# A pre-norm attention and quantised-FFN layer on one core: running maxima eight heads ahead, Wo and its loads in halves, border buffers moved, the last tile in halves

## The diff under test

- Maxima run eight heads (two whole steps) ahead instead of seven, so the transpose of the next step's maxima stands at place 2 of a step's 12 places instead of place 5, and VectorE's low part after maximum 3 instead of 9.
- Wo is loaded and split in 16 half chunks at steps 1 to 18, instead of 8 whole chunks at steps 6 to 8, 14 to 16, 22 and 23; the FFN weights come in 16 halves at steps 17 to 31 and behind, instead of eight whole chunks at steps 1 to 4.
- The first two attention outputs are loaded in quarters at steps 21 to 28, the inverse sums of tile 0 at step 26 and of tile 1 at step 30.
- `osh1`, `osl1`, `xr`, `y`, `yth`, `ytl0` now lie where the Q tiles lie, not `pt`; `yth` and `ytl` are double. The loads of x, of tile 2's output and inverses stand in step 31.
- Tile 15 is transposed inside tile 14's FFN product; its own FFN product, result and store are done in two halves.

```diff
-TURN_AT = 5
+TURN_AT = 2
-AHEAD = 7
+AHEAD = 8
-WO_STEPS = (6, 7, 8, 14, 15, 16, 22, 23)
+HALVES = 2 * CK
...
+        osh1, osl1 = sb("osh1", [P, CK, P], F32R), sb("osl1", [P, CK, P], F32R)
+        xr = sb("xr", [P, 2, D])
+        yth0, ytl0 = sb("yth0", [P, CK, P], F32R), sb("ytl0", [P, CK, P], F32R)
+        y, yth1 = sb("y", [P, D]), sb("yth1", [P, CK, P], F32R)
...
-        EARLY = {4: 0, 5: 7, 6: 14, 7: 21}
+        EARLY = {4: 0, 5: 8, 6: 16, 7: 24}
...
-                if s in (1, 2, 3, 4):
-                    for c in (2 * s - 2, 2 * s - 1):
-                        sp.dma_start(wi[:, c, :].bitcast(F32), wi_d[:, c, :]).then_inc(wi_in, 16)
-                if s + 1 in WO_STEPS:
-                    load_wo(WO_STEPS.index(s + 1))
-                if s == STEPS - 6:
-                    load_o(0)
-                    load_o(1)
+                if 1 <= s <= HALVES:
+                    load_wo(s - 1)
+                if s > HALVES:
+                    load_wi(s - HALVES - 1)
+                if 21 <= s < 29:
+                    load_o((s - 21) // 4, (s - 21) % 4)
+                if s == 26:
                     load_inv(0)
+                if s == STEPS - 2:
+                    load_inv(1)
+                if s == STEPS - 1:
+                    load_x2(0)
+                    load_x2(1)
+                    for part in range(4):
+                        load_o(2, part)
+                    load_inv(2)
...
             def ffn(t):
...
+                for halves in ((0, 1),) if t < TILES - 1 else ((0,), (1,)):
+                    for c in range(CK):
+                        for low, a in enumerate((yth[t % 2], ytl[t % 2])):
+                            for n in halves:
+                                last = pe.matmul(p_ff[:, n, :], a[:, c, :], wi[:, c, n * S:(n + 1) * S],
+                                                 start=(c == 0 and low == 0), stop=(c == CK - 1 and low == 1))
+                        if t == TILES - 2 and c == 5:
+                            turn_y(t + 1)
+                    last.then_inc(ff_done, 1)
...
-            for kb in range(4):
-                values(STEPS - 1, kb)
-                out_proj(0, 4 + kb)
+            values(STEPS - 1, 0)
+            out_proj(0, 4)
+            values(STEPS - 1, 1)
+            out_proj(0, 5)
+            values(STEPS - 1, 2)
+            values(STEPS - 1, 3)
+            out_proj(0, 6)
             for part in range(2):
                 totals(STEPS - 1, part)
+            out_proj(0, 7)
...
             def attend(s):
                 first = 4 * (4 * s + AHEAD)
                 for i in range(16):
                     if first + i < 4 * HEADS_ALL:
                         maximum(first + i)
-                    if i == 9 and s + 1 < STEPS:
+                    if i == 3 and s + 1 < STEPS:
                         max_low(s + 1)
...
+                    if i == 9 and 0 <= s - 3 < HALVES:
+                        wo_low(s - 3)
...
             for t in range(TILES):
                 if t + 1 < TILES:
                     norm(t + 1)
+                if t == TILES - 2:
+                    t_low(t + 1)
                 result(t)
-                if t + 1 < TILES:
+                if t + 1 < TILES - 1:
                     t_low(t + 1)
```

More of the change, by code:

```diff
@@ L99, in layer @@
         sums = sb("sums", [P, S])
-        xt0 = sb("xt0", [P, 2 * CK, S], F32R)
-        qst = [xt0[:, 4 * i:4 * i + 4, :] for i in range(4)]
         with ExitStack() as stage:
             sb = tensors(stage)
+            xt0 = sb("xt0", [P, 2 * CK, S], F32R)
+            qst = [xt0[:, 4 * i:4 * i + 4, :] for i in range(4)]
             wqh, wql = sb("wqh", [P, CK, D], F32R), sb("wql", [P, CK, D], F32R)
@@ L122, in layer @@
             kpos_raw = sb("kpos_raw", [P, S])
+        sb = tensors(ctx)
+        osh1, osl1 = sb("osh1", [P, CK, P], F32R), sb("osl1", [P, CK, P], F32R)
+        xr = sb("xr", [P, 2, D])
+        yth0, ytl0 = sb("yth0", [P, CK, P], F32R), sb("ytl0", [P, CK, P], F32R)
+        y, yth1 = sb("y", [P, D]), sb("yth1", [P, CK, P], F32R)
         sb = tensors(ctx, "right")
@@ L140, in layer @@
             sb = tensors(stage)
[L141 to L144, removed]
+            ytl1 = sb("ytl1", [P, CK, P], F32R)
             yo = sb("yo", [P, 2, D])
@@ L150, in layer @@
         osh, osl = (osh0, osh1), (osl0, osl1)
+        yth, ytl = (yth0, yth1), (ytl0, ytl1)
         p_s = ctx.enter_context(nc.psum_tensor("p_s", [P, 3, S], F32))
@@ L189, in layer @@
         o_out, inv_out = sem("o_out"), sem("inv_out")
-        wo_in = [sem(f"wo_in{i}") for i in range(2)]
+        wo_in = [sem(f"wo_in{i}") for i in range(4)]
         wo_hi, wo_lo, wi_in = sem("wo_hi"), sem("wo_lo"), sem("wi_in")
@@ L234, in turned_max, with wo_half @@
             return p_st[:, (TURN_AT if s > 0 else 2) % 3, 0:P]
+        def wo_half(w, h):
+            return w[:, h // 2 % (2 if w is ob else CK), S * (h % 2):S * (h % 2) + S]
         def flat(ap):
@@ L308, in store_o, with load_wo, load_wi @@
                 sp.dma_start(o_d[P * g:P * g + P, b * S:(b + 1) * S], o_st[:, :]).then_inc(o_out, 16)
-            def load_wo(c):
-                at_least(sp, wo_lo, c - 1)
-                sp.dma_start(ob[:, c % 2, :], wo_v[:, c, :]).then_inc(wo_in[c % 2], 16)
+            def load_wo(h):
+                at_least(sp, wo_lo, h - 3)
+                sp.dma_start(wo_half(ob, h), wo_v[:, h // 2, S * (h % 2):S * (h % 2) + S]).then_inc(wo_in[h % 4], 16)
+            def load_wi(h):
+                at = (slice(None), h // 2, slice(S * (h % 2), S * (h % 2) + S))
+                sp.dma_start(wi[at].bitcast(F32), wi_d[at]).then_inc(wi_in, 16)
             def attend(s):
@@ L323, in attend @@
                 if s % GROUPS == 6 and b >= 0:
-                    sp.wait_ge(inv_done, 4 * b + 4)
+                    sp.wait_ge(inv_done, 16 * b + 16)
                     sp.dma_start(inv_d[b, :, :], sums[:, :]).then_inc(inv_out, 16)
@@ L344, in load_x2, with load_o @@
                 sp.dma_start(xr[:, t % 2, :], x_rows[t * P:(t + 1) * P, :]).then_inc(xr_in[t % 2], 16)
-            def load_o(t):
+            def load_o(t, part):
                 if t < 2:
-                    sp.wait_ge(wo_lo, CK)
+                    sp.wait_ge(wo_lo, HALVES)
                 sp.wait_ge(o_out, 16 * GROUPS * (t // TPB + 1))
                 at_least(sp, o_lo, t - 1)
-                sp.dma_start(ob[:, t % 2, :].rearrange("p (g q) -> p g q", g=GROUPS),
-                             o_v[:, :, t * P:(t + 1) * P]).then_inc(o_in[t % 2], 16)
+                of = slice(2 * part, 2 * part + 2)
+                sp.dma_start(ob[:, t % 2, :].rearrange("p (g q) -> p g q", g=GROUPS)[:, of, :],
+                             o_v[:, of, t * P:(t + 1) * P]).then_inc(o_in[t % 2], 16)
             def load_inv(t):
@@ L363, in store @@
             def store(t):
-                sp.wait_ge(out_done, t + 1)
-                sp.dma_start(out_rows[t * P:(t + 1) * P, :], yo[:, t % 2, :]).then_inc(stored[t % 2], 16)
+                if t < TILES - 1:
+                    sp.wait_ge(out_done, t + 1)
+                    sp.dma_start(out_rows[t * P:(t + 1) * P, :], yo[:, t % 2, :]).then_inc(stored[t % 2], 16)
+                else:
+                    for n in range(2):
+                        half = slice(n * S, n * S + S)
+                        sp.wait_ge(out_done, t + 1 + n)
+                        sp.dma_start(out_rows[t * P:(t + 1) * P, half], yo[:, t % 2, half]).then_inc(stored[t % 2], 16)
             load_x(0, 0)
@@ L383, in _ @@
                 attend(s)
-            load_inv(1)
+            load_wi(HALVES - 1)
             store_o(STEPS - 1)
             sp.wait_ge(pv_done, STEPS)
-            load_x2(0)
             for dst, src in ((scale_b, w_scale.rearrange("n a -> a n")), (shift_b, w_zero.rearrange("n a -> a n")),
@@ L390, in _ @@
                 sp.dma_start(dst[:, :], src.to_broadcast([P, D])).then_inc(rows_in, 16)
[L391 to L394, removed]
+            for part in range(4):
+                load_o(3, part)
             load_inv(3)
@@ L398, in _ @@
                     if t == TILES - TPB - 4:
-                        sp.wait_ge(inv_done, 4 * B)
+                        sp.wait_ge(inv_done, 16 * B)
                         sp.dma_start(inv_d[B - 1, :, :], sums[:, :]).then_inc(inv_out, 16)
-                    load_o(t + 4)
+                    for part in range(4):
+                        load_o(t + 4, part)
                     load_inv(t + 4)
@@ L405, in _ @@
                     load_x2(t + 2)
-            for i in range(2):
-                sp.wait_ge(stored[i], 16 * (TILES // 2))
+            sp.wait_ge(stored[0], 16 * (TILES // 2))
+            sp.wait_ge(stored[1], 16 * (TILES // 2) + 16)
         @block.gpsimd
@@ L431, in o_normal @@
             def o_normal(t):
-                pool.wait_ge(o_in[t % 2], 16 * (t // 2) + 16)
+                pool.wait_ge(o_in[t % 2], 64 * (t // 2) + 64)
```

(81 more changed lines are left out.)

## The computation

```
def attn(h, Wq, Wkv, Wo):
    q = (h @ Wq).reshape(b, s, 32, 32)
    k, v = split(h @ Wkv)                       # 32 columns each
    scores = einsum("bqhd,bkd->bhqk", q, k) * 32 ** -0.5 + slope[h] * (kpos - qpos), causal
    return einsum("bhqk,bkd->bqhd", softmax(scores), v).reshape(b, s, h) @ Wo

w = (unpack_6bit(qweight) - zero_point) * scale   # 1024 x 1024
x = x + attn(layernorm(x), Wq, Wkv, Wo)
x = x + layernorm(x) @ w.T + bias
```

## The kernel as it stood

| what | value |
|---|---|
| median of 3 | 929.85 us (925.51 to 935.04) |
| profiled execution | 931.09 us, span 929.3 us |
| TensorE busy | 872.2 us, 94% |
| VectorE, ScalarE, GpSimd busy | 58%, 36%, 43% |
| TensorE on the chain that ended last | 87% |
| TensorE busy, attention, 270 to 530 us | 251.8 of 260 us |
| TensorE busy, 530 to 550 us | 15.26 of 20 us |
| TensorE busy, 604 to 627 us (border to the last stage) | 14.59 of 23 us |
| TensorE busy, 647 to 900 us | 253.0 of 253 us |
| TensorE busy, 900 to 930 us | 20.8 of 30 us |

### One profiled run, no edit

The page is one execution under the profiler, slowest core; times in us unless marked ns, Lnnn a source line. Parts: engine busy times, 40 slices in busy tenths (PEclk is TensorE's granted clock), DMA queues, the critical chain, the costliest instruction groups (busy, mean ns, idle before and its releaser), DMA issues.

```text
span 929.3 us, 13775 instructions
## 1 busy us (share of the span) xinstructions
PE 872.2 (94%) x4912; PEld 628.3 (68%) x4912; DVE 542.0 (58%) x1469; ACT 335.4 (36%) x639; POOL 397.0 (43%) x254
## 2 busy tenths in 40 slices
PE   2799999999999999999999979969999999999996
PEld 2578888888855555555555545548888888888884
DVE  6454362532566787888788757126656455554553
ACT  2422222221066666667666636321211112211110
POOL 0000000000048778888888858626345433454211
PEclk9899999999979999999999979988999999999997
DMA  4544554648348754464454461175333553334111
GB/s 153 164 156 122 176 153 153 176 120 212 101 107 225 201 140 106 115 165 117 111 145 130 114 143 46 48 202 139 90 91 93 145 124 105 90 91 135 47 46 45
DMA packets 86892, 117.17 MB, mean 126 GB/s; under 512 B 8020, under 2 KB 50004, under 8 KB 86744
## 3 DMA queue, kind: packets, MB, share of 16 engines
q1 hardware_dynamic: 86824, 116.30, 46.2%
HBM read 76.95 MB, written 38.93 MB: 125 GB/s over the span
## 4 chain that ended last, share of the span: by engine, by line
PE 87%; DMA 5%; DVE 5%; ACT 1%; SPq 1%; issue 1%; POOL 0%; DVEq 0%; POOLq 0%; ACTq 0%
PE p_o L505 19%; PE p_st L668 14%; PE p_st L586 10%; PE p_s L654 10%; PE p_s L559 9%; PE p_o L597 9%; PE p_o L654 8%; PE p_o L610 4%; DMA xt<-ml 2%; PE p_st L505 2%; PE p_s L498 1%; DMA raw<-in_wq_dram 1%; DVE spill L920 1%; DMA inv_b<-inv_d 1%; PE p_st L576 1%
## 5 line engine op out<-in xcount | busy, mean ns | idle before, releaser
L920 DVE CUSTOM_DVE_ANT_0 spill<-p_s,mask 128x128 bf16<-128x128 f32 (+3 forms) x512 | 225.4, 486 | 82.3 <-PE p_s L559 80.6
L415 POOL TENSOR_SCALAR_AFFINE_SELECT pt<-pt 128x512 f32<-128x512 f32 x128 | 90.1, 716 | 317.2 <-ACT pt L761 317.2
L761 ACT ACTIVATE pt<-p_st 128x512 f32<-128x512 f32 (+1 forms) x352 | 181.4, 561 | 102.0 <-PE p_st L586 96.6
L505 PE MATMUL p_o<-xt,wqh 128*128 128x512 f32 x512 | 171.8, 402 | 3.7 <-DVE wql L1021 3.7
L559 PE MATMUL p_s<-kst,xt 98*128 98x128 f32 (+3 forms) x512 | 152.3, 336 | 6.5 <-DVE mx L920 6.5
L586 PE MATMUL p_st<-xt,kst 100*128 100x512 f32 (+1 forms) x352 | 148.5, 425 | 8.4 <-DMA xt<-ml 6.4
L505 PEld LDWEIGHTS p_o<-xt,wqh 128*128 128x128 f32 x512 | 98.3, 192 | 24.8 <-DVE wql L1021 4.1
L559 PEld LDWEIGHTS p_s<-kst,xt 98*128 98x128 f32 x512 | 101.0, 200 | 20.0 <-issue 9.7
L422 POOL TENSOR_TENSOR pt<-pt 128x1536 f32<-128x1536 f32 x32 | 111.7, 3490 | 2.7
L586 PEld LDWEIGHTS p_st<-xt,kst 100*128 100x128 f32 x352 | 68.3, 195 | 63.6 <-ACT pt L761 27.7
L505 PE MATMUL p_o<-xt,wql 128*128 128x512 f32 x256 | 101.5, 396 | 0.0
(11 more groups left out here) (102 smaller groups left out, 1201.5 us busy)
## 6 DMA issues: line engine op xcount, KB each, us to landing
xt<-qh_d SPq DMA_DIRECT2D x64, 256.0 KB
xin<-in_x_dram SPq DMA_DIRECT2D x16, 512.0 KB, 3.9
qh_d<-qh SPq DMA_DIRECT2D x32, 256.0 KB, 2.6
ql_d<-ql SPq DMA_DIRECT2D x32, 256.0 KB, 3.2
xt<-ql_d SPq DMA_DIRECT2D x32, 256.0 KB
o_d<-o_st SPq DMA_DIRECT2D x32, 256.0 KB, 2.5
ob<-o_d SPq DMA_DIRECT2D x16, 512.0 KB, 6.5
inv_b<-inv_d SPq DMA_DIRECT2D x64, 128.0 KB, 5.8
```

The costliest lines, as they stand in the source:

```text
L415: pool.affine_select(out=own, in_=own, compare_op=ALU.is_ge, fill=0.0, base=0, pattern=[[0, 4], [1, P]], channel_multiplier=-1).then_inc(c ...
L505: last = pe.matmul(dst, w[:, c, cols], xs[:, c, :], start=(c == 0 and k == 0), stop=(c == CK - 1 and k == 2))
L761: act.activation(pt[s % 2][:, j:j + heads, PT_AT[kb]:PT_AT[kb] + KB_LEN[kb]], p_st[:, place(k) % 3, 0:heads * KB_LEN[kb]].rearrange("p (j ...
L920: dve.tensor_tensor_reduce(spill[:, SPILL_AT[qb]:SPILL_AT[qb] + keys], scores_of(n), mask[:, S - keys:S], 1.0, LOWEST, ALU.add, ALU.max, m ...
```

## Timing with the edit

Change in run time: -4.0%.

The kernel takes 892.77 us (median of four, 891.1 to 893.29) against 929.4 us before: a ratio of 0.960, 95% interval 0.9565 to 0.9635. The profiled execution took 891.1 us, with a span of 889.3 us against 929.3 us.

What follows compares the result with a forecast made beforehand. TensorE, busy 94% of the span, was taken as the bound; gains in late attention, other attention, border and end summed to 26.5 us off 929.85, less 2 us for new waits: 905 us, 8 in 10 between 894 and 917 us.

Steps and rivals of the forecast that it cites:

- the term for the plain run of the attention steps: Attention outside the late stop: about 8 us of TensorE idle time, of which 3 us should return.
- Wo in halves and deeper maxima: Attention outside the late stop: TensorE idle about 8 us, partly where VectorE splits whole Wo chunks; 3 us should return.
- The stop late in attention: Around step 26: spreading crowded loads and sending maxima earlier removes 4.7 us idle and slow-clock loss; 8 us.
- The border: Attention to FFN: three TensorE waits go, 9 us; faster first FFN product and matmuls behind the second wait, 5 us; 14 us.
- The end: Last result: VectorE's two operations of 1.24 us halve and the store is shorter; 1.5 us.
- The gap ahead of the last FFN product: Near the end: stays, since VectorE does low parts ahead of tile 14's result and the product waits for its PSUM.
- 2 us for small new waits: Allowance given back from the gain, as the Q tile is needed four scores sooner; 2 us.
- The strongest way to the other side: Attention's 32 steps: VectorE waits for ScalarE behind the transpose, delaying scores; 1 us a step, 935 us; slower 0.03.

## Looking back

### Why the prediction was right in its direction and too small in its size

**The main cause of the outcome is that TensorE stopped waiting for the running maxima in the attention stage, which gives 23.5 us of the 40.0 us between the two spans.** Its two largest parts are the loads late in that stage, spread over eight steps (the step that held them went from 18.91 to 10.90 us, 8.0 us), and VectorE's splits of Wo, moved away from GpSimd's additions (8.4 us). The prediction was 905 us, with a range of 894 to 917 us; the kernel takes 892.77 us. The reasons given were real; the term for the plain run of the attention steps was mis-sized, and that for the end too, by less.

- *Wo in halves and deeper maxima "should return 3 us" of about 8 us of idle time.* This is the step that failed: the attention steps other than the one with the stop returned some 15.6 us. Eight steps behind a whole split of Wo took 10.8 us against 9.74 us (8.4 us), the plain step went from 9.74 to 9.58 us (4.5 us over 28 steps), and five others had been long by 2.9 us together (all five are short without the deeper maxima too). With only Wo put back in whole chunks, split at the end of its steps, the changed kernel took 902.05 us, 9.3 us more, with eight waits of TensorE for the maxima of up to 0.9 us. With the whole chunks split behind maximum 9 of the next step it took 892.55 us. So neither the halving nor the lookahead is needed for this part; the place gives it. (Halves at the old place were not tried.)
- *Why the place counts.* At the end of a step VectorE's split (two inputs from SBUF) met GpSimd's addition and took 1.95 us; behind maximum 9 GpSimd stands between two selects, and it took 1.22 us. That is 0.74 us of the 1.2 us of a long step; the rest, which may be the scores that come next, was not separated. The Trainium skill, "SBUF — State Buffer", says in its section "Who interferes with whom" that a VectorE instruction with two SBUF inputs contends with a GpSimd instruction that reads SBUF, and in its "Summary: rules for kernel authors" that the second one to issue then blocks until the first finishes. This trace agrees to within 0.13 us: the split began at 330.48 us, the addition ended at 331.34 us, and the split ended at 332.43 us, which leaves 1.09 us behind the addition against 1.22 us for an undisturbed one.
- *Why the term came out small.* The 8 us of idle time were read rightly, and then only 3 us of them were counted. The list of waits before the change has them whole: eight waits for VectorE's maxima, 6.5 us, one behind each split of Wo, and two for the maxima's transfer, 1.7 us. All ten are gone in the changed kernel. The other 7 us don't show as idle time at all. A plain step was busy for 9.65 of 9.70 us before and for 9.60 of 9.60 us after, yet 0.16 us shorter with the same matmuls; the ends of matmuls are modelled in the profile, so a share of 100% does not mean that only fewer or faster matmuls can shorten a stretch. The period of a step shows the loss. And it could have been seen before the change: of the ten periods from 10.7 to 11.0 us eight are those of the steps listed for Wo, with a split of 1.94 to 1.96 us in each, where a subtraction of the same shape in the projection stage takes 1.23 us.
- *The lookahead.* With seven heads, the transpose at place 5 and the low part behind maximum 9 again, and all else as changed, the steps took 9.73 us and the kernel 895.74 us: about 3 us. No step behind a split became long.
- *The stop late in attention: 8 us.* Right, and for the reason given. The period of 18.91 us became one of 10.90 us, 8.0 us. Before, the maxima were issued within 0.9 us of VectorE's low part and their 8 KB then took 7.62 us, where the median was 1.9 us, with the DMA engines at a share of 0.88 from 530 to 550 us. With the loads spread but the maxima sent as late as before the transfer took 3.65 us and the period 10.77 us, so the spreading is enough for this gain. With the output loads together at step 26 again in the changed kernel it took 898.63 us, TensorE waited 5.65 us for the maxima, and the clock of that stretch was 0.83. But there most of the wait was another one than before: the maxima, sent earlier in the step, came 3.9 us late out of SyncE's queue, behind the issues of eight quarter loads and four of the inverse sums.
- *The border: 14 us.* Nearly right: 11.9 us, and 1.3 us more in the steps ahead of it. The reason was only half of it. With the early loads and ScalarE's place for its high part of output 1 put back the kernel took 898.9 us, 6.1 us more. With VectorE's wait for the rows of the FFN put back besides, which the change had dropped, it took 900.17 us, no more than the scatter of the two. The rest is read, not tested: TensorE's first wait of 2.91 us was 1.31 us with the totals ahead of the last output chunk and the loads still late. And before, ScalarE did tile 2's high part ahead of the copies of tile 0's transposed y, waited 6.12 us for GpSimd with it, and TensorE waited 3.63 us for the copies' low parts, with its next 32 matmuls at 10.42 us instead of 7.50 us. In the changed kernel the copies come first and start 0.7 us after the transpose; but GpSimd's part is ready at 587.30 us there, ahead of the transpose at 589.26 us, so with the early loads the old order would have had little left to wait for. The shares of the early loads and of the order overlap, and no run put that order back.
- *The end: 1.5 us.* Too small: 5.2 us. Halving the last result gave what was forecast, from the last matmul to the end 5.6 us before and 3.9 us after. The gap ahead of the last FFN product stayed, as forecast, and for the reason forecast: TensorE waits 2.17 us for VectorE's scaling of tile 14 to free the PSUM, against 2.90 us for the low part of tile 15 before. But the last product took 7.73 us at a granted clock of 1.00 against 10.48 us at 0.71. That is partly chance: in five of the seven traces with this ending, the gap being the same, it took 9.27 to 9.29 us, in one of them at a clock of 0.82. So of the 2.75 us about 1.2 us can be counted on.
- *2 us for small new waits.* Not seen. The earlier need for the Q tile cost nothing: 26 of 28 steps run at 9.55 to 9.58 us.
- *The strongest way to the other side, VectorE waiting for ScalarE behind each transpose and holding back TensorE.* It didn't happen. VectorE waited for ScalarE's high part of the maxima once, 1.3 us, in the last of the 32. TensorE's matmuls wait for the low part itself in no step, and for its transfer once, 1.08 us, in the period of 10.90 us; its weight loads wait for the low part 0.6 us in a step, beside other work.

The parts undone one by one add up to 24.3 us (9.3 + 3.0 + 5.9 + 6.1) of the 36.6 us between the medians; the rest, with the ending and the orders of TensorE and ScalarE at the border, is known from the traces alone.

### What to carry to other kernels

In a loop that repeats, print the period of every pass and look at which passes are long and what they alone contain; here a busy share of 97% (251.8 of 260 us) stood over steps that became 6% shorter, without the one with the stop. Place VectorE's two-input work over SBUF in a gap of GpSimd's, before thinking about cutting it into pieces. Small transfers on the critical path should not stand in one queue behind big ones: spread the big ones over the passes, and count the issues as well as the bytes.

### What the hardware showed that was not expected

- The same subtraction of 128 x 1024 took 1.95 us beside GpSimd's addition and 1.22 us in its gap, and GpSimd's pair of selects took 2.21 us instead of 1.22 us right behind the meeting: both engines lost.
- The 8 KB of the maxima took 7.62 us behind the loads of step 26 before the change, against a median of 1.9 us, and with the slower clock behind it that step was 9.2 us longer than a plain one.
- With the same gap of 2.2 us ahead of it, the last FFN product of 32 matmuls took 7.73 us in two traces and 9.27 to 9.29 us in five. A gain that comes from the clock behind a short gap needs more than one trace.
- Two waits in a row at the border were not additive: a wait of 4.3 us that was put back cost 1.3 us in the medians and 0.8 us at the border, since a wait of 3.3 us behind it vanished.
